# Rotary scores of a latent attention: a block diagonal of two heads on 128 rows, or head by head on 64 rows

### What is the reference?

```python
qc = q @ w_q_down                                            # (b, 1024, 96)
q_nope = (qc @ w_q_up).reshape(b, lq, H, HD)                 # H = 16, HD = 64
q_rope = _rope((qc @ w_q_rope).reshape(b, lq, H, R), arange(lq))      # R = 64
k_rope = _rope(kv_c @ w_k_rope, arange(lk))                  # one for all heads, lk = 77
scores = (einsum('bqhd,bkhd->bhqk', q_nope, k_nope)
          + einsum('bqhr,bkr->bhqk', q_rope, k_rope)) * scale
attn = softmax(where(good, scores, neg))
out = einsum('bhqk,bkhd->bqhd', attn, v).reshape(b, lq, H * HD) @ w_out
```

### What does the change do?

Each rotary product of a slot becomes two, one by head: 64 rows (the head's half of the partitions) by 77 columns. The two go to different PSUM banks, so the slots now pair head s with head s + 4 of the same half of the heads; the weights `wr` are loaded in that order by four transfers in place of one (c_w counts 20 in place of 17). `krbd` and the rotation are as they were.

```diff
-CW = 17
+CW = 20
...
-            sp.dma_start(wr[:].rearrange("c q r -> c (q r)"), io["L1_xattn_w_q_rope"]).then_inc(c_w, 16)
+            for c in range(2):
+                for a in range(2):
+                    h0 = RD * (HC * c + HC // 2 * a)
+                    sp.dma_start(wr[:, NP2 // 2 * c:NP2 // 2 * (c + 1), RD * a:RD * a + RD],
+                                 io["L1_xattn_w_q_rope"][:, h0:h0 + HC // 2 * RD].rearrange("c (s r) -> c s r", r=RD)).then_inc(c_w, 16)
...
                 def rope(g):
                     wait(pe, sC["rot_ready"], 4 * (n + 1) + g + 1)
                     for q in range(2):
+                        at_k = LK * (2 * (g % 2) + q)
                         for w in range(2):
-                            last = nc.tensor.matmul(ps[:, g, 2 * LK * q:2 * LK * (q + 1)], rot[:, g, w, q, :],
-                                                    krbd[:, w, v].rearrange("p a k -> p (a k)"),
-                                                    start=False, stop=q == 1 and w == 1, skip_group_check=True)
+                            for a in range(2):
+                                r = slice(RD * a, RD * a + RD)
+                                last = nc.tensor.matmul(ps[:, g // 2 * 2 + a, at_k:at_k + LK], rot[r, g, w, q, :], krbd[r, w, v, a, :],
+                                                        start=False, stop=w == 1, skip_group_check=True)
                     if g % 2:
                         last.then_inc(sC["s_ps"], 1)
```

### What did one profiled run look like?

The page is one execution under the profiler, slowest core; times in us unless marked ns, Lnnn a source line. Parts: engine busy times, 40 slices in busy tenths (PEclk is TensorE's granted clock), DMA queues, the critical chain, the costliest instruction groups (busy, mean ns, idle before and its releaser), DMA issues.

```text
span 758.6 us, 14160 instructions
## 1 busy us (share of the span) xinstructions
PE 694.6 (92%) x4292; PEld 597.9 (79%) x4293; DVE 503.8 (66%) x1270; ACT 245.6 (32%) x695; POOL 206.8 (27%) x239
## 2 busy tenths in 40 slices
PE   6799999988988999999968999999999988999997
PEld 6589898755976777777747999999999986777775
DVE  5866666566632455455468887878878874777774
ACT  1355455424242323333341223232332322222221
POOL 0610101060004221221115344344344452212211
PEclk9899999968599999999987999999999996999999
DMA  8950000022012111110130000000000000000000
GB/s 251 314 161 0 0 0 0 1 70 87 25 59 95 42 35 28 41 36 26 21 111 2 1 2 2 0 0 0 0 0 0 0 0 1 15 21 14 21 21 21
DMA packets 24416, 28.88 MB, mean 38 GB/s; under 512 B 4835, under 2 KB 22277, under 8 KB 23877
## 3 DMA queue, kind: packets, MB, share of 16 engines
q1 hardware_dynamic: 20405, 21.34, 9.0%
q0 software_dynamic: 1872, 5.11, 2.5%
q10 hardware_dynamic: 2112, 2.10, 0.8%
HBM read 24.35 MB, written 4.19 MB: 38 GB/s over the span
## 4 chain that ended last, share of the span: by engine, by line
PE 77%; DVE 8%; issue 7%; POOL 3%; ACT 2%; DMA 2%; DVEq 1%; SPq 0%; POOLq 0%; ACTq 0%
PE ps L1511 13%; PE ps L1676 11%; PE ps L1602 8%; PE ps L1580 8%; PE ps L1332 5%; PE ps L1340 4%; PE ps L1504 4%; PE ps L1467 2%; PE ps L1595 2%; PE ps L1589 2%; PE ps L1361 2%; PE ps L1306 2%; DVE psm L1119 1%; PE ps L1322 1%; PE ps L1690 1%
## 5 line engine op out<-in xcount | busy, mean ns | idle before, releaser
L1511 PE MATMUL ps<-w,work 128*128 x468 | 122.0, 388 | 7.0 <-ACT work L657 6.6
L1008 DVE TENSOR_TENSOR work<-ps,b 128x256 f32<-128x256 f32 x117 | 49.6, 424 | 77.0 <-PE ps L1511 77.0
L1511 PEld LDWEIGHTS ps<-w,work 128*128 128x128 f32 x468 | 81.0, 192 | 18.8 <-issue 10.0
L1602 PE MATMUL ps<-krbd,rot 128*128 128x154 f32 x512 | 81.0, 302 | 8.0 <-DVE rot L1101 8.0
L1602 PEld LDWEIGHTS ps<-krbd,rot 128*128 128x128 f32 x512 | 72.8, 195 | 10.3 <-DVE rot L1101 10.2
L472 POOL DMA_INDIRECT lg_all<-xn_dram,tok_i x39 | 37.1, 951 | 158.0 <-PE ps L1504 89.5
L657 ACT ACTIVATE work<-ps 128x256 f32<-128x256 f32 x117 | 44.8, 383 | 103.0 <-PE ps L1504 102.9
L497 POOL TENSOR_TENSOR pc<-pc,pmax 128x616 f32<-128x616 f32 x32 | 38.9, 1217 | 69.8 <-DVE pmax L1113 69.8
L493 POOL TENSOR_TENSOR pc<-pc,psm 128x616 f32<-128x616 f32 x32 | 39.0, 1220 | 41.9 <-DVE psm L1121 41.9
L1201 DVE SCALAR_TENSOR_TENSOR acc<-ps,gates,acc 128x256 f32<-128x256 f32 x96 | 46.3, 482 | 5.5 <-PE ps L1676 2.8
L1580 PE MATMUL ps<-vw_hi,pcT_hi 128*128 128x256 f32 (+1 forms) x160 | 48.3, 302 | 0.0
(11 more groups left out here) (245 smaller groups left out, 1578.6 us busy)
## 6 DMA issues: line engine op xcount, KB each, us to landing
w<-in_L_ffn_w SPq DMA_DIRECT2D x6, 1024.0 KB, 13.7
b<-in_L_ffn_b SPq DMA_DIRECT2D x3, 1024.0 KB, 5.5
x<-in_x ACTq DMA_DIRECT2D x4, 512.0 KB, 9.4
xn_dram<-payload SPq DMA_DIRECT2D x16, 128.0 KB, 1.7
we<-in_L_ffn_We SPq DMA_DIRECT2D x2, 1024.0 KB, 6.6
out<-y SPq DMA_DIRECT2D x16, 128.0 KB, 1.7
trig<-in_c_trig SPq DMA_DIRECT2D x1, 1024.0 KB, 10.6
b<-in_L_xattn_w_out SPq DMA_DIRECT2D x1, 1024.0 KB, 12.4
```

The costliest lines, as they stand in the source:

```text
L1008: nc.vector.tensor_tensor(h0[:, s], ps[:, s, D:2 * D], b0[:, l, bass.ds(e, 1), :].squeeze(1), ALU.add).then_inc(sB["l_sb"], 1)
L1511: last = nc.tensor.matmul(ps[:, s, D:2 * D], hT[:, s, m, :], w0[:, bass.ds(e, 1), l, m, :].squeeze(1), start=m == 0, stop=m == DK - 1)
L1602: last = nc.tensor.matmul(ps[:, g, 2 * LK * q:2 * LK * (q + 1)], rot[:, g, w, q, :], krbd[:, w, v].rearrange("p a k -> p (a k)"), start=Fa ...
```

### How fast was the old version?

| | before |
|---|---|
| time, median of 3 | 759.21 us (759.12 to 759.96) |
| profiled execution's span | 758.6 us |
| PE busy | 694.6 us (92%), 4292 matmuls |
| PEld busy | 597.9 us (79%) |
| DVE busy | 503.8 us (66%) |
| second attention, 420.00 to 433.30 us | PE 13.30, DVE 11.15, POOL 6.06 us busy; granted clock 1.00 |
| chain that ended last, 420 to 560 us | L1602 25.7%, L1580 25.3%, issue 13.5%, L1595 7.0% |

### Faster or slower?

The edit cost 1.7% of the run time.

The changed kernel took 774.85 us (median of 4, 773.76 to 775.96) against 759.59 us for the kernel before in the same comparison (759.12 to 764.67): ratio 1.0174, 95% interval 1.0140 to 1.0207. On a second chip it took 773.50 us against 762.68 us, ratio 1.0162 (1.0123 to 1.0201). It is slower, by 11 to 15 us. The profiled execution's span is 772.0 us, 13.4 us over the 758.6 us of before.

The account below looks back on a forecast made before the run. TensorE was taken to set the second attention's pace: 0.86 us per group side by side plus 0.26 for entry and exit gives 1.12 against 1.04, 5 us over 64 groups, so 764 us, range 748 to 785.

Parts of the forecast that it names:

- The loss it named, +5 us: Second attention: a rotary group takes 1.12 us, 0.08 more than now, 5 us over 64 groups; slower had chance 0.51.
- The row halves work side by side: Rotary groups, second attention: two concurrent streams, 8 steps of 108 ns, 0.86 us a group, saving 0.18 us, 12 us in all.
- Entering and leaving the split array: Around each rotary group of the second attention: a detour of 0.26 us, read from two 8-row records in the last stage.
- VectorE would swallow part of a gain: Second attention: VectorE's work is unchanged, busy 11.15 us of a 13.3 us tile, so it absorbs part; no size given.

### Why the prediction held in direction and range, and where its sum was off

The forecast was 764 us, range 748 to 785, slower likelier than faster; 774.85 us came out. The loss it named, +5 us, was a third of the measured one, and over half of the measured one came from a term that the sum did not have. That the time still fell inside the range is owed to the width of the range. Three steps carried the forecast, and one was missing.

*The row halves work side by side, so a group of sixteen 64-row records takes 8 steps of 108 ns, 0.86 us, instead of 1.04.* This held, and the array that works as two halves of 64 rows is called the split array here. With two groups of split products placed back to back the second adds 0.89 us, against 1.05 us for a full-array group; with the same sixteen records on full rows a group takes 1.74 us and the kernel 814.33 us. The Trainium skill ("TensorE: Matmul & The Clock Gate", Part 3, Packing small matmuls) says that matmuls on distinct row groups run concurrently and that a weight load overlaps running matmuls when its row group differs; the 52 ns from load to load here, against 108 on the full array, agree.

*Entering and leaving the split array costs 0.26 us, once per group.* The mechanism was right and the term too small. The forecast had read it from a pair of 8-row records in the last stage, one place only. Two groups with their neighbours take 2.70 us where they took 2.35. Since each group saves 0.16 us (1.05 less 0.89), each entry and exit costs (0.35 + 0.32) / 2 = 0.34 us. With two groups placed together, so that one entry and exit falls away, the same stretch takes 2.40 us, which puts that one at 0.30. With half of the entries and exits the kernel took 767.99 us, only 1.0060 of the kernel before, and a steady tile (one in the middle of the stage) took 13.96 us against 13.91 when groups on all 128 rows were placed together in the same way. The Trainium skill ("TensorEngine Tiling (Array Packing)", Tiling Modes, Key Properties) says "Mode switching requires drain"; the 0.17 us without any load ahead of a group that waits for nothing else is in line with that.

*VectorE would swallow part of a gain.* It swallowed part of the loss. At 0.18 us more for a group, four groups would lengthen a tile by 0.70 us, but the steady tile grew by 0.35, from 13.91 to 14.26. The second group of each tile starts when VectorE delivers the rotation. Before, in two neighbouring tiles, with the idle time ahead of the group in brackets:

```profile
488.45 1.31 PE L1602 MATMUL ps<-krbd,rot 128*128 128x154 f32 x8 [0.54 <-DVE rot L1101]
...
502.52 1.31 PE L1602 MATMUL ps<-krbd,rot 128*128 128x154 f32 x8 [0.81 <-DVE rot L1101]
```

After:

```profile
486.82 1.12 PE L1609 MATMUL ps<-krbd,rot 64*128 64x77 f32 x16 [0.67 <-DVE rot L1105]
...
500.95 1.12 PE L1609 MATMUL ps<-krbd,rot 64*128 64x77 f32 x16 [0.34 <-DVE rot L1105]
```

This group is followed by the next line after 1.05 us before and after, so its entry is hidden in the wait; that leaves three groups, 0.53 us. The wait itself is shorter by 0.17 us per tile in the mean of the two (0.68 and 0.51). What is left of the estimate is 0.36 us, which fits the measured 0.35; no run isolates this step. Over fifteen tiles it came to 5.6 us, near the 5 us forecast, but by two errors that cancel: too small a price per group, and no account of what the wait hides.

*Missing altogether: the clock.* The prediction took every group at full speed. The largest part of the profiled difference, 7.8 of 13.4 us, is in the first tile: TensorE comes into the second attention at 1.2 GHz, and with the narrow products it stayed there until about 433 us, 31 us into the stage instead of 7 (granted clock 0.50 and 0.53 in two stretches of 14 us that had been at 0.87 and 1.00). It was not for lack of work: TensorE was busy 13.47 and 14.00 of those 14 us. Nor is it the split array: with the 77-column products on all 128 rows the clock stayed at 0.50 for 28 us into the stage (in the first two tiles only) and for 38 us (in all). When the 64-row products of the first two tiles streamed 154 columns, half of them zeros, the clock rose as before the change (0.84 and 1.00), and the first tile took 31.8 us instead of 38.2, against 30.5 before the change. So by these profiles at least 6.5 of the 7.8 us are the slow clock, and narrow records are what kept it slow. In the whole kernel the wide records brought 2.8 us (770.68 against 773.50 on one chip), with ranges that overlap: the clock's dips ahead of the stage vary from run to run, and a second profile of the changed kernel lost 11.9 us in the first tile after it had reached the stage 3.4 us earlier than the kernel before. For full clock the Trainium skill ("TensorE: Matmul & The Clock Gate", Why this matters for your kernels) advises to keep TensorE continuously busy; the measurement differs here, since 14.00 busy us of 14 stood beside a granted clock of 0.53.

The main cause of the measured slowdown is therefore twofold: narrow 77-column products that left TensorE at 1.2 GHz for 31 us into the stage instead of 7 (7.8 us in the first tile of the profile compared), and four entries and exits of the split array per tile at about 0.34 us each, more than the 0.16 us that a group gains by its halves working side by side (5.6 us in the fifteen later tiles, 4.0 in the second profile).

### What carries over to other kernels?

Splitting a matmul into row halves trades streamed columns for weight loads, and the halves do overlap, but each change between split and full array has a price (0.34 us here), so group the split products or leave them out: with two groups together a steady tile lost only 0.05 us, and the kernel 0.6% where it had lost 1.6 to 1.7%. Before cutting columns in a stage that TensorE enters at 1.2 GHz, read the granted clock there; a busy TensorE with short records can stay slow where longer records bring the clock up. Divide a difference by stage and by first and steady tile before explaining it, since a mean per tile would have hidden both causes.

### What did the runs show of the hardware that was not expected?

TensorE stayed at 0.50 to 0.53 with 14 of 14 us busy when its rotary records had 77 columns, on 64 or on 128 rows (21 to 41 us into the stage, in five profiles), and rose 7 to 9 us into the stage when they had 154, zeros included (three profiles). Full-array records of 77 columns came 109 ns apart (1.74 us for sixteen), no faster than the 108 ns of records with 34 columns, and 64-row records alternating between the halves came about every 52 ns. The placement of the clock's dips ahead of the changed stage moved between executions: the changed kernel reached the stage at 401.88 us in one profile and at 395.59 us in another.
